# One-hots of the targets' lanes on ScalarE, as one less the distance, in a four-layer graph network

### What is the reference?

```python
def layer0(x, src, dst, etype):                      # cut
    h_src_t = log_map_zero(x)[src]
    msg_h = exp_map_zero(einsum over the edge's relation: h_src_t @ rel_weight[etype])
    diff_t = log_map_zero(mobius_add(x[src], -x[dst]))
    score = leaky_relu(einsum('ed,ehd->eh', diff_t, attn_vec[etype]))
    ex = exp(score - segment_max(score, dst)[dst])
    alpha = ex / segment_sum(ex, dst)[dst]
    w = alpha * 2.0 / (1.0 - C * sum(msg_h * msg_h) + 1e-6)
    num = segment_sum(w[..., None] * msg_h, dst)
    den = segment_sum(w, dst) + 1e-6
    return exp_map_zero(mean over heads of log_map_zero(project_to_ball(num / den)))
x = layernorm(x + layer0(...)); x = layernorm(x + layer1(...)); ...
```

### Which lines change?

The one-hots leave VectorE. ScalarE makes them one step at a time at the end of its own step: four activations (one for each column, on 128 lanes) give the absolute distance between the lane's number and the target's lane, and one on all 512 elements gives the positive part of one less that distance, which is 1 on the target's lane and 0 elsewhere. The lanes are held in f32, since they now come in as a bias by partition. The one-hots are laid out by column, not with the four columns interleaved, and so are read contiguously by the transposes and by the widening. They are held for 16 steps in place of 18. The temporary `lg` shares the place of `l1`, and `low` that of `fwd`.

```diff
-OHS = 18
+OHS = 16
...
-        oh = s.sb("oh", [P, OHS, P, S], BF16)
+        oh, off = s.sb("oh", [P, OHS, S, P], BF16), s.sb("off", [P, S, P], BF16)
...
-        fwd, bwd, low = (s.sb(n, [P, P]) for n in ("fwd", "bwd", "low"))
+        fwd, bwd = (s.sb(n, [P, P]) for n in ("fwd", "bwd"))
+        low = fwd
...
             def turn_one_hots(u):
-                pe.wait_ge(oh_ready, u // 2 + 1)
+                pe.wait_ge(oh_ready, u + 1)
...
-                    m = pe.transpose(turned[:, j, :], oh[:, u % OHS, :, j], g.ident_b[:])
+                    m = pe.transpose(turned[:, j, :], oh[:, u % OHS, j, :], g.ident_b[:])
...
+            def one_hots(u):                       # on ScalarE
+
+                if u >= OHS:
+                    act.wait_ge(oh32_ready, u - OHS + 1)
+                    act.wait_ge(turned_ready, u - OHS + 1)
+                if u:
+                    act.wait_ge(oh_ready, u)
+                for j in range(S):
+                    m = act.activation(off[:, j, :], g.count4[:, :, 0], ACT.Abs, bias=g.lane_col[:, u * S + j:u * S + j + 1], scale=-1.0)
+                m.then_inc(off_ready, 1)
+                act.wait_ge(off_ready, u + 1)
+                act.activation(oh[:, u % OHS], off[:], ACT.Relu, bias=g.one[:], scale=-1.0).then_inc(oh_ready, 1)
+
             act.wait_ge(primed, 1)
+            for u in range(2):
+                one_hots(u)
...
-                    act.copy(oh32[:, p % 2], oh[:, p % OHS].rearrange("p n j -> p j n")).then_inc(oh32_ready, 1)
+                    act.copy(oh32[:, p % 2], oh[:, p % OHS]).then_inc(oh32_ready, 1)
                 for r in rounds[1:2]:
                     empty_bank(r, at[1])
+                if 2 <= t + 3 < STEPS:
+                    one_hots(t + 3)
...
-            def one_hots(u):                       # on VectorE
-
-                if u >= OHS:
-                    dve.wait_ge(oh32_ready, u - OHS + 2)
-                dve.tensor_tensor(oh[:, u % OHS:u % OHS + 2], g.count4[:].unsqueeze(1).to_broadcast([P, 2, P, S]),
-                                  g.lane_col[:, u * S:(u + 2) * S].rearrange("p (k j) -> p k j", k=2).unsqueeze(2).to_broadcast(
-                                      [P, 2, P, S]), ALU.is_equal).then_inc(oh_ready, 1)
...
-            for t in range(-3, LAST):
+            for t in range(LAST):
                 b, ph = phase(t)
                 p = t - LAG
-                if t % 2 and t + 3 < STEPS:
-                    one_hots(t + 3)
-                if t < 0:
-                    continue
...
-            g.msg_col, g.lane_col = l0.sb("msg_col", [P, COLS], I32), l0.sb("lane_col", [P, COLS], BF16)
+            g.msg_col, g.lane_col = l0.sb("msg_col", [P, COLS], I32), l0.sb("lane_col", [P, COLS])
```

More of the change, by code:

```diff
@@ L750, in attention @@
         gram, qd = s.sb("gram", [P, BLOCK]), s.sb("qd", [P, 2, BLOCK])
-        w = {n: s.sb(f"w_{n}", [P, BLOCK]) for n in ("u", "a", "m", "den", "inv", "b", "t", "poly", "rt", "lg", "l1", "l2")}
+        w = {n: s.sb(f"w_{n}", [P, BLOCK]) for n in ("u", "a", "m", "den", "inv", "b", "t", "poly", "rt", "l1", "l2")}
         z, z2, score = (s.sb(n, [P, H, BLOCK]) for n in ("z", "z2", "score"))
         brk = s.sb("brk", [P, 2, P + 1])
-        fwd, bwd, low = (s.sb(n, [P, P]) for n in ("fwd", "bwd", "low"))
+        fwd, bwd = (s.sb(n, [P, P]) for n in ("fwd", "bwd"))
+        low = fwd
         cin = s.sb("cin", [P, 2])
@@ L774, in attention @@
         landed = [s.sem(f"landed{k}") for k in range(RING)]
-        (primed, cleared, static_loaded, oh_ready, turned_ready, ohT_ready, oh32_ready, xd_ready, qd_ready, products,
+        (primed, cleared, static_loaded, off_ready, oh_ready, turned_ready, ohT_ready, oh32_ready, xd_ready, qd_ready, products,
          val_ready, val_pool, ex_scaled, part_ready, part_taken, hot_ready, counted, evacuated, flushed, block_loaded, block_done) = (
-            s.sem(n) for n in ("primed", "cleared", "static_loaded", "oh_ready", "turned_ready", "ohT_ready", "oh32_ready", "xd_ready",
+            s.sem(n) for n in ("primed", "cleared", "static_loaded", "off_ready", "oh_ready", "turned_ready", "ohT_ready", "oh32_ready", "xd_ready",
                                "qd_ready", "products", "val_ready", "val_pool", "ex_scaled", "part_ready", "part_taken", "hot_ready",
@@ L999, in _ @@
                 if 0 <= p < STEPS:
-                    act.wait_ge(oh_ready, p // 2 + 1)
+                    act.wait_ge(oh_ready, p + 1)
                     if p >= 2:
                         act.wait_ge(part_ready, 2 * (p - 1))
-                    act.copy(oh32[:, p % 2], oh[:, p % OHS].rearrange("p n j -> p j n")).then_inc(oh32_ready, 1)
+                    act.copy(oh32[:, p % 2], oh[:, p % OHS]).then_inc(oh32_ready, 1)
                 for r in rounds[1:2]:
                     empty_bank(r, at[1])
+                if 2 <= t + 3 < STEPS:
+                    one_hots(t + 3)
         @block.vector
@@ L1147, in scores @@
                 dve.wait_ge(logs_ready, b + 1)
-                lg = m(dve.tensor_tensor(w["lg"][:], w["l1"][:], w["l2"][:], ALU.subtract))
+                lg = m(dve.tensor_tensor(w["l1"][:], w["l1"][:], w["l2"][:], ALU.subtract))
                 after(lg)
-                lg = m(dve.scalar_tensor_tensor(w["lg"][:], w["lg"][:], 4.5, w["rt"][:], ALU.mult, ALU.mult))
+                lg = m(dve.scalar_tensor_tensor(w["l1"][:], w["l1"][:], 4.5, w["rt"][:], ALU.mult, ALU.mult))
                 after(lg)
-                df = m(dve.scalar_tensor_tensor(w["poly"][:], w["poly"][:], 9.0, w["lg"][:], ALU.add, ALU.subtract))
+                df = m(dve.scalar_tensor_tensor(w["poly"][:], w["poly"][:], 9.0, w["l1"][:], ALU.add, ALU.subtract))
                 after(df)
@@ L1155, in scores @@
                 after(df)
-                ra = m(dve.tensor_tensor(w["poly"][:], w["poly"][:], w["lg"][:], ALU.add))
+                ra = m(dve.tensor_tensor(w["poly"][:], w["poly"][:], w["l1"][:], ALU.add))
                 after(ra)
```

### What does the profiler show before the change?

One profiled execution on the slowest core, in us unless ns is written; L12 is line 12 of the kernel. 1 busy time (PEld: TensorE's weight loads), 2 busy tenths in 40 slices (PEclk: granted clock), 3 DMA queues, 4 the chain that ended last, 5 costly groups with the idle time before them and its releaser, 6 DMA issues. The chain is left out here.

```text
span 1758.1 us, 32746 instructions
## 1 busy us (share of the span) xinstructions
PE 1297.5 (74%) x9376; PEld 1040.8 (59%) x9376; DVE 1475.5 (84%) x3336; ACT 849.1 (48%) x1686; POOL 1033.0 (59%) x1125
## 2 busy tenths in 40 slices
PE   1456525788777777777778787877777777679997
PEld 0212224666666666666666666666666665259787
DVE  6667845799999999999999999999999997855555
ACT  1777833454555554555554545545555543312651
POOL 3165457777777777777777777777777751000000
PEclk8678865699999999999999999899999998798999
DMA  4265765666666666666666666655666640920000
GB/s 113 24 233 230 303 243 151 176 176 177 177 177 177 174 178 176 177 177 177 175 178 171 177 175 174 170 172 168 177 173 177 177 141 13 375 104 1 2 2 20
DMA packets 88386, 278.64 MB, mean 158 GB/s; under 512 B 26420, under 2 KB 30489, under 8 KB 83408
## 3 DMA queue, kind: packets, MB, share of 16 engines
q0 software_dynamic: 56128, 164.32, 35.2%
q1 hardware_dynamic: 31932, 111.18, 16.6%
q10 hardware_dynamic: 160, 1.05, 0.3%
HBM read 191.49 MB, written 84.99 MB: 157 GB/s over the span
## 5 line engine op out<-in xcount | busy, mean ns | idle before, releaser
L847 POOL DMA_INDIRECT att_ring<-message_table,l_msg_col x856 | 920.3, 1075 | 276.9 <-issue 256.8
L891 PE MATMUL att_part<-att_val,att_oh 128*128 128x265 f32 x1712 | 487.4, 432 | 186.4 <-ACT att_oh L1003 146.8
L956 ACT CAST att_windows<-att_cnt 128x500 f32 x400 | 229.7, 574 | 574.6 <-PE att_cnt L911 568.5
L891 PEld LDWEIGHTS att_part<-att_val,att_oh 128*128 128x128 f32 x1712 | 337.6, 207 | 277.5 <-ACT att_oh L1003 199.6
L879 PE MATMUL att_xd<-l_node,att_ohT 128*128 x1712 | 246.6, 289 | 31.7 <-issue 24.7
L1081 DVE TENSOR_TENSOR att_val<-att_ring,att_ex 128x1056 f32<-128x1056 f32 x210 | 262.3, 1249 | 4.3 <-issue 0.2
L879 PEld LDWEIGHTS att_xd<-l_node,att_ohT 128*128 128x128 f32 x1712 | 219.1, 200 | 40.8 <-issue 40.1
L911 PE MATMUL att_cnt<-att_cell_h,att_lane_h 128*128 128x100 bf16 x1600 | 217.9, 268 | 0.0
L1067 DVE TENSOR_TENSOR g_sums<-g_sums,att_part 128x265 f32 x428 | 181.4, 424 | 32.6 <-PE att_part L891 20.0
L911 PEld LDWEIGHTS att_cnt<-att_cell_h,att_lane_h 128*128 128x128 bf16 x1600 | 143.8, 116 | 33.2 <-issue 7.5
L1003 ACT CAST att_oh<-att_oh 128x512 f32<-128x512 bf16 x214 | 141.3, 661 | 8.2 <-PE att_part L891 8.2
(11 more groups left out here) (357 smaller groups left out, 1795.4 us busy)
## 6 DMA issues: line engine op xcount, KB each, us to landing
matrix<-att_windows SPq DMA_DIRECT2D x80, 525.0 KB
message_table<-tab_row SPq DMA_DIRECT2D x25, 1476.0 KB, 6.4
tail_matrix<-matrix SPq DMA_DIRECT2D x8, 1950.0 KB, 25.0
att_ring<-message_table,l_msg_col POOLq DMA_INDIRECT x856, 3.2
tail_matrix<-matrix SPq DMA_DIRECT2D x2, 1975.0 KB, 29.1
att_brk<-breaks SPq DMA_DIRECT2D x27, 64.5 KB
rows<-prep_f SPq DMA_DIRECT2D x2, 816.0 KB
prep_w<-in_L_gnn_rel_weight ACTq DMA_DIRECT2D x2, 512.0 KB, 6.2
```

The lines of the kernel that those rows point to most:

```text
L847: pool.indirect_dma_start(out=ring[:, t % RING, j, :], out_offset=None, in_=g.msg_dram[:, :], in_offset=bass.IndirectOffsetOnAxis(ap=g.msg ...
L891: m = pe.matmul(part[j][:, 0:OUTC], oh32[:, p % 2, 2 * j + h, :], val[:, p % 2, 2 * j + h, :], start=(h == 0), stop=(h == 1))
L956: act.copy(windows[:, bass.ds(at, BANKW)], cnt[r % 2][:, 0:BANKW]).then_inc(evacuated, 1)
```

### How fast was the old version?

| what | before |
|---|---|
| median of 3 runs | 1762.09 us |
| profiled execution: its own time, its span | 1759.93 us, 1758.1 us |
| busy share of the span: PE, VectorE, ScalarE, GpSimd | 74%, 84%, 48%, 59% |
| gathers of the attention, first and last start | 279.3 us and 1436.7 us |
| mean granted TensorE clock | 0.901 |

### Faster or slower?

Run time went up by 2.7%.

The change made the kernel slower. It takes 1807.11 us (1802.18 to 1812.11, 4 runs) against 1763.91 us for the kernel before on the same occasions: a ratio of 1.027, 95% interval 1.0233 to 1.0307. The two medians lie 43 us apart, while the ratio stands for about 47 us; on later occasions the kernel before took 1759.87 to 1762.29 us, 45 to 47 us less than this one. The profiled execution took 1803.20 us, with a span of 1801.3 us.

The account below looks back on a forecast made before the run. The prediction took VectorE and GpSimd as nearly level in the attention, with gathers a floor of 5.50 us a step. Its sum was 1762 - 20 (slot waits) - 8 (closer finish) - 3 (shorter gathers) = 1731, said as 1732 us, range 1714 to 1758 us.

Parts of the forecast that it names:

- the work vanishes: ScalarE in most attention steps: some 1.7 us of new work a step fits into idle waits for the counts, 2.57 and 3.50 us.
- run late by half a microsecond, which VectorE's order absorbs: ScalarE in the step with root and logarithms: less idle time, perhaps half a microsecond late, at no cost through VectorE's order.
- Taking the work off VectorE pays 28 us and more: Attention: with the gathers as floor, VectorE's lighter load saves 20 us of slot waits and some 8 us after the last gather.
- Three terms of the sum: The forecast's sum over the attention: 1762 - 20 - 8 - 3 = 1731 us, given as 1732 us.
- The 20 us of waiting for slots: GpSimd in the attention: some 20 us of waiting for a free slot, all counted as saved.
- 2 to 5 us off: GpSimd's gathers: may get a little shorter as VectorE does less beside them, 2 to 5 us allowed.
- 5.50 us: GpSimd in the attention: gathers and their issue alone set a floor of (920.3 + 256.8) / 214 = 5.50 us a step.
- The way to the other side: ScalarE, in order and with table loads, brings widened one-hots late: 0.4 us a step, +86 us, 1848 us; slower by over 2%: 0.06.

### Why was the prediction wrong?

The prediction said 1732 us, 1714 to 1758 us; the measured time is 1807.11 us, slower by 2.7%, which it had given a chance of 6 in 100.

**The main cause.** ScalarE's new work, 1.97 us a step, costs the time where it stands right before and right behind the square root and the logarithms, at the ends of two of every eight steps. With the one-hots left out at those two places alone the kernel took 1760.39 us, the time of before; left out in four of eight steps far from the table loads, 1776 to 1814 us; left out everywhere, 1769.05 us. How the work there costs time is shown in part. Ahead of the root ScalarE had 1.40 us of idle time beside two table loads of 1.28 us, so TensorE's step gets 0.4 us longer, which is some 12 us over the 27 blocks of eight steps. Most of the rest is TensorE running at a lower clock: it was busy for 37.9 us more with the same instructions, and its idle time before the sums did not grow (175.7 us, and 186.4 us before). Why the clock fell is open.

**The step "the work vanishes" in ScalarE's idle time, in most steps.** Right in the ordinary steps: three quarters of the work stays on ScalarE at no cost in the kernel of 1760.39 us, in which GpSimd gathers without ever waiting for a slot. Its size was a little off: 1.97 us measured, 1.7 us forecast, since an activation on 128 elements with a bias by partition takes 400 ns, where the forecast took a copy of 124 elements at 0.25 us for it, and starts 0.30 us after the one before, and the last on 512 elements takes 722 ns where the plain copies take 581 ns. The Trainium skill, page "ScalarE: Activation LUTs", section "What ACT_TABLE_LOAD costs", gives about 280 ns + 0.833 ns an element for an activation whose bias is a pointer; by that, estimates of 387 and 707 ns. The trace agrees, with 400 and 722 ns.

**In the step with the root it may "run late by half a microsecond, which VectorE's order absorbs".** This is the step that failed. The half microsecond was right: TensorE's step with the root and the logarithms (phase 0 of the eight steps of a block), from the start of its sums to the next start, took 6.02 us with the work left out there, and 6.46 us with it (medians). The absorbing was wrong, because the delay doesn't land on VectorE. ScalarE copies the counts out late, widens the one-hots late, and TensorE's next sums come late; VectorE then waits for the sums, 107.5 us before its additions instead of 32.6 us. And half a microsecond in each block of eight steps is only about a fifth of the loss. Between the kernel after and the one without the work at the two places a block differs by 46.50 - 44.37 = 2.13 us. In that, TensorE's busy time makes up 37.2 - 35.6 = 1.6 us, for the same instructions; its granted clock was 0.93 on average over the blocks instead of 0.96. The forecast had no term for the clock.

What a fall of the clock costs is seen behind the step with the root: after 1.94 us of waiting for the widened one-hots eight sums took 3.52 us at a clock of 0.56, instead of 2.03 us at 1.00. The Trainium skill, page "TensorE: Matmul & The Clock Gate", section "What's actually happening", says that the throttled state is the default and that activity releases it, with a clock of 1.2 or 2.4 GHz; the trace agrees as far as both levels show, with the lower one behind a stretch in which TensorE did little. But this fall isn't the loss: it comes in the kernel before as often (in 17 of 23 blocks, and in 13 of 22 after), behind a wait of 2.02 us, and now and then the clock stays at 1.00 behind the same wait. What grew is the number of slow steps elsewhere: apart from the one behind the root's, 9 steps of TensorE had a clock under 0.9 before, 5 in the kernel of 1760.39 us, and 25 after, all of these in phases 2, 5 and 6 of the eight. That TensorE's busy time took the larger part of the loss is measured; why the work around the root brings these falls in later steps is open, as the total of TensorE's idle time was the same with it and without (159 and 158 us in 800).

**Taking the work off VectorE pays 28 us and more, down to the pace of the gathers.** This failed too. With the one-hots made by nobody the kernel took 1769.05 us, 0.56% over before (0.36 to 0.75%). Three terms of the sum were wrong. The 20 us of waiting for slots were 12.5 us, since 7.6 us of them come once, at the start, and are no wait for a slot; and 6.5 us of the 12.5 us stayed. The gathers, for which the sum took 2 to 5 us off, took 944.1 us instead of 920.3 us, which is a floor of (944.1 + 258.8) / 214 = 5.62 us a step and not 5.50 us; why they got longer is open. And the sum looked at only two engines. The loop of TensorE and ScalarE, in which the counts are copied out, then one-hots widened, then the next sums begin, has a period of about 5.2 us in ordinary steps (5.5 us in phase 5) and 6 us in those of phases 0 and 4, at full clock, and with its slower stretches lies level with both. In the page before it showed as TensorE's idle time before the sums:

```profile
L891 PE MATMUL att_part<-att_val,att_oh 128*128 128x265 f32 x1712 | 487.4, 432 | 186.4 <-ACT att_oh L1003 146.8
```

Of 186.4 us, 146.8 were ended by the widened one-hots; the forecast passed this over for VectorE's higher busy share. That two floors lie level is shown by taking work off each, in the kernel in which nobody makes one-hots: a quarter fewer gathers gave 1761.94 us, half the counting products 1759.83 us, both at once 1716.40 us.

**The way to the other side.** It was named (ScalarE late with the widened one-hots) with 0.4 us a step and 1848 us. The place was this one, but the lateness itself was 0.4 us in eight steps; with the lower clock the whole came to 0.2 us a step (5.8 against 5.59 us). It was given too small a chance, because the forecast checked two ordinary steps of ScalarE row by row and the tight step only in words.

### What carries over to other kernels?

When work moves to an engine with idle time, look up the idle time in the step in which that engine is fullest, and compare it with the new work there: 1.40 us were to be had where 1.97 us came, while the average over all steps had room. When several engines are level, taking work off one of them is worth nothing until the others are lighter too; the waits of the profile before name them, the busy shares don't. Here the work was free in six steps of eight; who could make the one-hots of the other two wasn't tried. And a delay that is small where it arises can cost more through TensorE's clock: compare TensorE's busy time before and after, and not only its waits.

### What did the hardware show that was not expected?

- In one execution of one kernel (the one in which nobody makes one-hots) a block of 8 steps took from 43.0 us at a granted clock of 0.99 to 49.1 us at 0.85; over the 22 blocks of each profile the block's time and its clock were correlated by -0.71 to -0.95 in the kernels with all gathers and all counts. TensorE never waited for more than 2.4 us in those stretches, and the clock still fell.
- The time of a gather on GpSimd goes with what VectorE does beside it. In the kernel before most take 0.95 to 1.0 us; those that run mainly beside a weighing take 1.23 us on average, up to 1.9 us, and those beside the comparisons for `cell_h` 1.17 us. With the one-hots gone from both engines the mean rose, from 1075 to 1103 ns, and GpSimd's waits for a free slot from 500 to 1300 us fell from 10.7 to 4.7 us. Why the mean rose is open.
- Two more functions on ScalarE, in every step, brought no more table loads: three in each block, as before.
